# Four corner matmuls for z, B and C in a vision tower's scan projection

## The chip, the cores and the metric

The kernel runs on one core of a Trainium2 chip as a single launch. The metric is device microseconds (us). TensorE (PE) does the matmuls, VectorE (DVE) and ScalarE (ACT) the elementwise work, GpSimd (POOL) issues transfers and scatters here, and SyncE (SP) issues the large loads.

## What is computed

```python
# tokens: 64 patches of 28x28x3 per image, 128 images, projected to 128, plus a class token
h = tok(x)                                    # (128, 65, 128)
# selective scan over each image's 65 tokens, on the layer-normed h
v, hs = split(swapaxes(ln(h) @ in_proj_w.T))   # 64 channels each
v, hs = silu(conv3(v)), silu(conv3(hs))
dt, Bm, Cm = split(hs.T @ hs_proj_w.T, [8, 16])  # 8, 8 and 8 columns
delta = softplus(dt @ dt_proj_w.T + 2 * dt_proj_b)
y = scan(hs, delta, -exp(A_log), Bm, Cm) + hs * D_param   # 8 states
h = h + concat(v, y) @ out_proj_w.T
# mixture of 6 experts, each token to its best one: gelu(x @ w1[e]) @ w2[e], gated
h = h + moe(ln(h))
```

## The kernel before

The 128 images are worked in G = 16 chunks of eight. The partitions 0 to 63 hold the 64 channels of the first four images of a chunk (half 0), the partitions 64 to 127 those of the other four (half 1); FW = 4 x 65 = 260 columns. Everything is f32. `psB`, `psZ`, `psO` and `psR` are PSUM tensors of their own.

The loop over periods c = 0 to 15 is the same on each engine, and each engine's order of work is written out by hand. In period c, TensorE runs the 18 k-tiles of the token matmul of chunk c (`tok_ktile`, L391, 512 columns each, and in even periods the remainder for two chunks at L405), and between them small matmuls of earlier chunks: `front` (L437, L442) and `variance` (L450) of chunk c - 1, `out_proj` (L477) and `rows` (L485) of chunk c - 3, and ahead of k-tile 13 `project` (L462, L463) of chunk c - 1. `project` reads the silu output `u` (`vu`, 128 x 260) and makes two products: `psB` (32 x 260), B and C of both halves, with a weight `lhs_bc` of 128 x 32, and `psZ` (128 x 260), the input of softplus, with `lhs_z`, 128 x 128. Both weights are block diagonal: `lhs_bc` has its columns 0 to 15 in the rows of half 0 and 16 to 31 in those of half 1, `lhs_z` has two blocks of 64 x 64.

ScalarE's `bc_and_z` waits for both, copies `psB` to `bcs` (L664), then makes from `psZ` what softplus needs (L665 to L670); VectorE finishes `delta` (`softplus`, L931 to L940), and ScalarE makes the decays `dA` (L679). GpSimd's `store_bc` writes `bcs` to the scratch tensor `bcd` in DRAM (L1225); `spread_b` and `spread_c` wait for that and read it back to all partitions in eight copies (`bcr`, L1234), which VectorE's `inputs` (L867) and `times_c` (L873) use one period and two periods later. From k = 11 on, GpSimd also scatters nine rows' worth of tokens per chunk behind the copies (L1207; 32 scatters of batch 0 over the chunks 11 to 14), once VectorE has made their slots. VectorE's `evacuate` (L858) turns the token matmul of a chunk into `hb`, for which `front` waits. SyncE's `batch_there(0)` (L319) waits for all scatters of batch 0 before it loads rows for the experts. After the loop come the last chunks' stages, mixed with the expert steps (`expert_step`, L520 to L558). On ScalarE the copies and normalised rows stand ahead of `bc_and_z` of chunk 15.

Of the kernel before, what the change touches and what calls it, by code (L numbers as in the profile page):

```python
# [7 lines left out]
ACT = mybir.ActivationFunctionType  # L8
# [14 lines left out]
CH = D // 2  # L23
# [10 lines left out]
FW = HB * L  # L34
# [39 lines left out]
def tower(nc, x_main, x_rem, w_main, w_rem, early, late, w1, w2, consts, out):  # L74
    ctx = ExitStack()
    with ctx:
        def sb(name, shape, dt=F32):
            return ctx.enter_context(nc.sbuf_tensor(name, shape, dt))

        def sem(name):  # L80
            return ctx.enter_context(nc.semaphore(name))
# [24 lines left out]
        lhs_z = sb("lhs_z", [128, D])  # L106
        lhs_bc = sb("lhs_bc", [128, 32])
# [13 lines left out]
        vh = sb("vh", [128, 2, HB, L + 2])  # L121
        cv = sb("cv", [128, 2, HB, L])
        vu = sb("vu", [128, 3, 2, FW])
        bcs = sb("bcs", [32, FW])
        zb = sb("zb", [128, FW])
        eb = sb("eb", [128, FW])
        lnb = sb("lnb", [128, FW])
# [35 lines left out]
        psZ, psB, psO, psR = ps[2:6]  # L163

        xsd = nc.dram_tensor("expert_scratch", [(E * RB + 1) * XR, RW], F32).ap()
        bcd = nc.dram_tensor("bc_scratch", [2, 32, FW], F32).ap()
# [64 lines left out]
        s_zbc = sem("s_zbc")  # L231
        s_bc_out = sem("s_bc_out")
        s_bcw = sem("s_bcw")
# [147 lines left out]
        def _(pe):  # L381
# [72 lines left out]
            def project(k):  # L454
                pe.wait_ge(s_silu, k + 1)
                if k == 0:
                    pe.wait_ge(s_late, 1)
                else:
                    pe.wait_ge(s_zo, k)
                    pe.wait_ge(s_bc_out, k)  # L460
                u = vu[:, k % 3, 1, :]
                pe.matmul(psB[0:32, 0:FW], lhs_bc[:, :], u, start=True, stop=True)  # L462
                pe.matmul(psZ[:, 0:FW], lhs_z[:, :], u, start=True, stop=True).then_inc(s_zbc, 1)  # L463

            def out_proj(k):
                pe.wait_ge(s_zy, k + 1)
# [94 lines left out]
            for c in range(G):  # L561
                for t in range(KT):
                    if c == 0 and t == 9:
                        setup_1()
                    if c == 0 and t == 14:
                        setup_2()
                    if t == 2 and live(c - 1):
                        front(c - 1)
                    if t == 5 and live(c - 1):
                        variance(c - 1)  # L570
                    if t == 7 and live(c - 3):
                        out_proj(c - 3)
                    if t == 13 and live(c - 1):
                        project(c - 1)
                    if t == 14 and live(c - 3):
                        rows(c - 3)
                    if t == 17 and c == ROUTE_AT:
                        ranks(0, c - 2)
                    tok_ktile(c, t)
            front(G - 1)  # L580
            variance(G - 1)
            out_proj(G - 3)
            rows(G - 3)
            project(G - 1)
            turn_rows(0)
            turn_rows(1)
# [21 lines left out]
        def _(act):  # L608
# [50 lines left out]
            def bc_and_z(k):  # L659
                act.wait_ge(s_zbc, k + 1)  # L660
                if k >= 1:
                    act.wait_ge(s_bcw, 16 * k)
                    act.wait_ge(s_delta, k)
                nc.scalar.activation(bcs[:, :], psB[0:32, 0:FW], ACT.Copy).then_inc(s_bc_out, 1)  # L664
                nc.scalar.activation(eb[:, :], psZ[:, 0:FW], ACT.Abs, bias=b2col)  # L665
                nc.scalar.activation(zb[:, :], psZ[:, 0:FW], ACT.Identity, bias=b2col)
                nc.scalar.drain()
                nc.scalar.activation(eb[:, :], eb[:, :], ACT.Exp, scale=-1.0)
                nc.scalar.drain()
                nc.scalar.activation(lnb[:, :], eb[:, :], ACT.Ln, bias=onecol).then_inc(s_zo, 1)  # L670
# [76 lines left out]
            for c in range(G):  # L747
                if c == ROUTE_AT:
                    route_rstd(0, c - 3)
                if live(c - 1):  # L750
                    rstd(c - 1)
                if live(c - 3):
                    class_columns(c - 3)
                if live(c - 1):
                    silu_tables()
                    silu(c - 1)
                    log_exp_tables()
                    bc_and_z(c - 1)
                if c == ROUTE_AT:
                    route_exp(0)  # L760
                if live(c - 3):
                    copy_rows(c - 3)
                if live(c - 1):
                    decay(c - 1)
# [7 lines left out]
            norm_rows(0)  # L772
            norm_rows(1)
            bc_and_z(G - 1)
            route_exp(1)
            xp_out(0)
# [425 lines left out]
        @block.gpsimd  # L1202
        def _(pool):
            last_token = nc.gpsimd.to_reg(B * L - 1)

            def scatter(b, t):
                nc.gpsimd.indirect_dma_start(out=xsd, out_offset=bass.IndirectOffsetOnAxis(ap=slot[:, t:t + 1], axis=0),  # L1207
                                             in_=hrow[:, t, :], in_offset=None).then_inc(s_scat[b], 16)

            def store(a):  # L1210
                pool.wait_ge(s_ys, a + 1)
                for t in range(2):
                    nc.gpsimd.nop(nofuse=True)
                    x = xs_sb[:, a % NU, t, :]
                    nc.gpsimd.indirect_dma_start(out=out.rearrange("b l d -> (b l) d"),  # L1215
                                                 out_offset=bass.IndirectOffsetOnAxis(ap=x[:, O_TK:O_TK + 1].bitcast(I32), axis=0),
                                                 in_=ys_sb[:, a % NY, t, :], in_offset=None, bounds_check=last_token,
                                                 oob_is_err=False).then_inc(s_add[a % NU], 16)

            def store_bc(k):  # L1220
                pool.wait_ge(s_bc_out, k + 1)
                if k >= 2:
                    pool.wait_ge(s_bin[k % 2], 64 * (k // 2))
                    pool.wait_ge(s_cin[k % 2], 64 * (k // 2))
                nc.gpsimd.dma_start(bcd[k % 2], bcs[:, :]).then_inc(s_bcw, 16)  # L1225

            def spread(k, kind, landed):


                for part in range(2):  # L1230
                    for half in range(2):
                        j, p = (2 * half + kind) * NS, CH * half + 32 * part
                        src = bcd[k % 2, j:j + NS, :].rearrange("(o g j) f -> o g (j f)", o=1, g=1)
                        nc.gpsimd.dma_start(bcr[p:p + 32, k % 2, kind * NS * FW:(kind + 1) * NS * FW],  # L1234
                                            src.broadcast_to([8, 4, NS * FW])).then_inc(landed, 16)

            def spread_b(k):
                pool.wait_ge(s_bcw, 16 * (k + 1))
                if k >= 2:
                    pool.wait_ge(s_dbu, k - 1)  # L1240
                spread(k, 0, s_bin[k % 2])

            def spread_c(k):
                if k >= 2:
                    pool.wait_ge(s_hc, k - 1)
                spread(k, 1, s_cin[k % 2])


            first_rows = list(range(*BATCH[0]))
            deal = [0, 9, 18, 27, len(first_rows)]  # L1250
            for k in range(G):
                store_bc(k)
                spread_b(k)
                spread_c(k)
                if k == ROUTE_AT:
                    pool.wait_ge(s_slots, 1)
                if ROUTE_AT <= k < ROUTE_AT + 4:
                    for t in first_rows[deal[k - ROUTE_AT]:deal[k - ROUTE_AT + 1]]:
                        scatter(0, t)
            for b in range(1, LAST):  # L1260
                pool.wait_ge(s_slots, b + 1)
                for t in range(*BATCH[b]):
                    scatter(b, t)
            for a in range(NXT):
                store(a)
                if a == 10:
                    pool.wait_ge(s_slots, LAST + 1)
                    for t in range(*BATCH[LAST]):
                        scatter(LAST, t)
# [62 lines left out]
```

## Time and profile before

| | |
|---|---|
| median of three timed runs | 590.42 us (588.5 to 593.85) |
| the profiled execution | 587.1 us, its span 585.3 us |
| TensorE busy | 529.7 us, 91% |
| VectorE, ScalarE, GpSimd busy | 383.1, 260.7, 234.1 us |
| mean granted TensorE clock | 0.958 |

Busy time is what an engine's instructions cover; matmul ends are modelled, so starts are the more reliable. Each f32 matmul stands in the profile as two weight loads and two matmul records. The granted clock is TensorE's: 1.00 is 2.4 GHz and 0.50 is 1.2 GHz. The chain of work that ended last is followed back from the last instruction, at each step to what released it.

### The profile page before, as it was taken

What the parts mean: (1) busy time and instruction counts of PE and PEld (TensorE: products, weight loads), DVE (VectorE), ACT (ScalarE), POOL (GpSimd) and SP (SyncE); (2) the same over time, 40 slices, a digit from 0 to 9 for tenths busy, and PEclk for the clock granted to TensorE, in tenths of its full rate; (3) what the DMA queues carried; (4) which work ended last, traced back from release to release, by engine and by line L of the source; (5) the groups of instructions that cost most, each with busy time, mean ns of one, the idle gap of its engine ahead of it and who ended that gap; (6) DMA issues with size and microseconds to landing.
All of it is one profiled execution on the core that took longest, in us unless ns stands there. A gap on an engine that the chain in (4) does not pass through costs nothing.

```text
span 585.3 us, 7275 instructions
## 1 busy us (share of the span) xinstructions
PE 529.7 (91%) x1961; PEld 300.0 (51%) x1961; DVE 383.1 (65%) x811; ACT 260.7 (45%) x517; POOL 234.1 (40%) x289
## 2 busy tenths in 40 slices
PE   5799999999999999999989799657999897999980
PEld 2334444444444434434434244335788786888870
DVE  1122889989889879889998798969774632233220
ACT  0115454544444445445344353557544543444530
POOL 0003023113113023023064758618877777544452
PEclk9899999999999999999999899956999999999996
DMA  8968997897897997997978886457556678777620
GB/s 339 370 216 279 380 348 276 325 334 276 324 345 269 328 350 247 352 331 262 338 291 263 300 265 232 164 153 257 162 174 184 186 209 201 224 208 197 183 75 0
DMA packets 54761, 149.48 MB, mean 255 GB/s; under 512 B 12720, under 2 KB 25235, under 8 KB 50624
## 3 DMA queue, kind: packets, MB, share of 16 engines
q1 hardware_dynamic: 38320, 103.75, 53.8%
q0 software_dynamic: 15264, 43.50, 20.7%
q10 hardware_dynamic: 1136, 1.76, 0.8%
q8 instruction: 16, 0.26, 0.2%
q14 instruction: 25, 0.20, 0.1%
HBM read 138.58 MB, written 11.10 MB: 256 GB/s over the span
## 4 chain that ended last, share of the span: by engine, by line
PE 61%; POOL 9%; issue 8%; DVE 7%; DMA 6%; ACT 2%; DVEq 2%; SPq 2%; ACTq 1%; POOLq 0%
PE ps L391 29%; PE ps_up L535 9%; PE ps L547 9%; POOL expert_scratch L1207 6%; DMA par<-late 3%; DVEq L806 2%; POOL bcr L1234 2%; DMA bc_scratch<-bcs 2%; PE ps_up L442 2%; PE ps L485 2%; PE ps L477 2%; PE ps_up L437 2%; PE ps L520 1%; PE ps L405 1%; PE ps L463 1%
## 5 line engine op out<-in xcount | busy, mean ns | idle before, releaser
L391 PE MATMUL ps<-ring,wt 128*128 128x512 f32 x576 | 270.1, 609 | 6.0 <-DMA wt<-w_main 6.0
L391 PEld LDWEIGHTS ps<-ring,wt 128*128 128x128 f32 x576 | 105.6, 193 | 129.5 <-issue 122.6
L1225 POOL DMA_DIRECT2D bc_scratch<-bcs x16 | 8.7, 543 | 229.4 <-ACT bcs L664 229.4
L1215 POOL DMA_INDIRECT tokens_out<-ys,ring x76 | 74.0, 973 | 48.3 <-DVE ys L1118 31.2
L1207 POOL DMA_INDIRECT expert_scratch<-hrow,slot x65 | 83.0, 1277 | 22.4 <-issue 19.2
L1234 POOL DMA_DIRECT2D bcr<-bc_scratch x128 | 68.2, 563 | 40.9 <-DMA bc_scratch<-bcs 40.8
L535 PE MATMUL ps_up<-wt,ring 128*128 128x256 f32 x304 | 76.9, 399 | 4.5 <-ACT ring L734 2.4
L1118 DVE SCALAR_TENSOR_TENSOR ys<-ps,ring 128x128 f32<-128x128 f32 x76 | 23.1, 345 | 76.9 <-PE ps L558 76.6
L925 DVE TENSOR_TENSOR_SCAN dB<-dA,dB 128x2080 f32<-128x2080 f32 x16 | 71.9, 4492 | 1.5
L547 PE MATMUL ps<-ring 128*128 128x256 f32 x304 | 72.3, 381 | 0.3 <-ACT wt L742 0.3
L679 ACT ACTIVATE dA<-delta,acol 128x256 f32<-128x256 f32 x128 | 52.8, 495 | 33.0 <-DVE delta L937 33.0
L535 PEld LDWEIGHTS ps_up<-wt,ring 128*128 128x128 f32 x304 | 57.7, 200 | 12.2 <-issue 4.4
L547 PEld LDWEIGHTS ps<-ring 128*128 128x128 f32 x304 | 58.1, 192 | 8.6 <-issue 0.6
L734 ACT ACTIVATE ring<-ps_up 128x1024 f32<-128x1024 f32 x38 | 38.8, 1022 | 49.1 <-PE ps_up L535 49.1
L879 DVE TENSOR_TENSOR dB<-dB 128x1040 f32<-128x1040 f32 (+2 forms) x48 | 37.9, 790 | 4.2 <-issue 0.5
L867 DVE TENSOR_TENSOR dB<-du,bcr 128x2080 f32<-128x2080 f32 x16 | 37.2, 2325 | 1.5
L873 DVE TENSOR_TENSOR dB<-dB,bcr 128x2080 f32<-128x2080 f32 x16 | 37.2, 2325 | 1.5
L643 ACT ACTIVATE rs<-ps_up,epsc 128x256 f32<-128x256 f32 x16 | 7.6, 473 | 58.0 <-PE ps_up L450 58.0
L894 DVE TENSOR_TENSOR vh<-ps_up,rs 128x256 f32<-128x256 f32 x32 | 12.0, 417 | 30.0 <-ACT rs L645 30.0
L909 DVE SCALAR_TENSOR_TENSOR cv<-vh,par,cv 128x260 f32<-128x260 f32 x64 | 28.5, 487 | 2.4
L651 ACT ACTIVATE vu<-cv 128x520 f32<-128x520 f32 x16 | 10.2, 638 | 41.3 <-DVE cv L909 41.3
L616 ACT ACT_TABLE_LOAD x18 | 23.1, 1283 | 6.3 <-issue 6.0
(168 smaller groups left out, 523.3 us busy)
## 6 DMA issues: line engine op xcount, KB each, us to landing
ring<-x_main SPq DMA_DIRECT2D x96, 768.0 KB, 6.0
bcr<-bc_scratch POOLq DMA_DIRECT2D x128, 260.0 KB, 6.8
ring<-w SPq DMA_DIRECT2D x76, 256.0 KB, 3.1
ring<-expert_scratch SPq DMA_DIRECT2D x38, 138.0 KB, 2.9
ring_rem<-x_rem SPq DMA_DIRECT2D x16, 96.0 KB, 10.0
tokens_out<-ys,ring POOLq DMA_INDIRECT x76, 3.1
wt<-w_main ACTq DMA_DIRECT2D x6, 192.0 KB, 9.3
expert_scratch<-hrow,slot POOLq DMA_INDIRECT x65, 4.9
```

The costliest lines, as they stand in the source:

```text
L391: m = pe.matmul(psT[c % 2][:, :], wt[:, t, :], ring[:, t // SK, (t % SK) * CW:(t % SK + 1) * CW], start=(t == 0 and c % 2 == 0), stop=last)
L535: m = pe.matmul(ps_up[:, c * XR:c * XR + XR], w1e[:, b % NW, c * 128:c * 128 + 128], xe[:, b % 2, :], start=True, stop=True)
L547: m = pe.matmul(psDn[:, 0:XR], w2e[:, b % NW, c * 128:c * 128 + 128], hid[:, b % 2, c, :], start=(c == 0), stop=(c == 3))
L679: i = nc.scalar.activation(by_image(by_state(dA[:, k % 2, :])[:, n, :], L)[:, :, 1:L], by_image(delta[:, :], L)[:, :, 1:L], ACT.Exp, scale ...
L734: nc.scalar.activation(hid[:, b % 2, :, :], ps_up[:, :].rearrange("p (c f) -> p c f", c=4), ACT.Gelu).then_inc(s_hid, 1)
L867: nc.vector.tensor_tensor(by_state(dB[:, :]), du[:, :].rearrange("p (o f) -> p o f", o=1).broadcast_to([128, NS, FW]), by_state(bcr[:, k % ...
L873: nc.vector.tensor_tensor(dB[:, :], dB[:, :], bcr[:, k % 2, NS * FW:2 * NS * FW], ALU.mult).then_inc(s_hc, 1)
L879: nc.vector.tensor_tensor(dB[:, 0:w * FW], dB[:, 0:w * FW], dB[:, w * FW:2 * w * FW], ALU.add)
L925: nc.vector.tensor_tensor_scan(dB[:, :], dA[:, k % 2, :], dB[:, :], 0.0, ALU.mult, ALU.add).then_inc(s_scan, 1)
L1207: nc.gpsimd.indirect_dma_start(out=xsd, out_offset=bass.IndirectOffsetOnAxis(ap=slot[:, t:t + 1], axis=0), in_=hrow[:, t, :], in_offset=No ...
L1215: nc.gpsimd.indirect_dma_start(out=out.rearrange("b l d -> (b l) d"), out_offset=bass.IndirectOffsetOnAxis(ap=x[:, O_TK:O_TK + 1].bitcast( ...
L1234: nc.gpsimd.dma_start(bcr[p:p + 32, k % 2, kind * NS * FW:(kind + 1) * NS * FW], src.broadcast_to([8, 4, NS * FW])).then_inc(landed, 16)
```

## The change

`project` makes four matmuls instead of two: for each half one with 64 rows and 16 columns for B and C and one with 64 rows and 64 columns for z. B and C of half 0 go to the partitions 64 to 79 of `psB`, those of half 1 to the partitions 0 to 15, so each of the four matmuls has one corner of 64 by 64 of the array. `bcs` grows to 80 partitions, ScalarE copies it in two parts (16 partitions each), GpSimd stores it with two transfers, and the waits on `s_bcw` count 32 for a chunk instead of 16.

```diff
--- before.py
+++ after.py
@@ -121,7 +121,7 @@
         vh = sb("vh", [128, 2, HB, L + 2])
         cv = sb("cv", [128, 2, HB, L])
         vu = sb("vu", [128, 3, 2, FW])
-        bcs = sb("bcs", [32, FW])
+        bcs = sb("bcs", [CH + 16, FW])
         zb = sb("zb", [128, FW])
         eb = sb("eb", [128, FW])
         lnb = sb("lnb", [128, FW])
@@ -459,8 +459,12 @@
                     pe.wait_ge(s_zo, k)
                     pe.wait_ge(s_bc_out, k)
                 u = vu[:, k % 3, 1, :]
-                pe.matmul(psB[0:32, 0:FW], lhs_bc[:, :], u, start=True, stop=True)
-                pe.matmul(psZ[:, 0:FW], lhs_z[:, :], u, start=True, stop=True).then_inc(s_zbc, 1)
+
+                for half in range(2):
+                    r, q = slice(CH * half, CH * half + CH), CH - CH * half
+                    pe.matmul(psB[q:q + 16, 0:FW], lhs_bc[r, 16 * half:16 * half + 16], u[r, :], start=True, stop=True)
+                    m = pe.matmul(psZ[r, 0:FW], lhs_z[r, r], u[r, :], start=True, stop=True)
+                m.then_inc(s_zbc, 1)
 
             def out_proj(k):
                 pe.wait_ge(s_zy, k + 1)
@@ -659,9 +663,11 @@
             def bc_and_z(k):
                 act.wait_ge(s_zbc, k + 1)
                 if k >= 1:
-                    act.wait_ge(s_bcw, 16 * k)
+                    act.wait_ge(s_bcw, 32 * k)
                     act.wait_ge(s_delta, k)
-                nc.scalar.activation(bcs[:, :], psB[0:32, 0:FW], ACT.Copy).then_inc(s_bc_out, 1)
+                for q in (CH, 0):
+                    i = nc.scalar.activation(bcs[q:q + 16, :], psB[q:q + 16, 0:FW], ACT.Copy)
+                i.then_inc(s_bc_out, 1)
                 nc.scalar.activation(eb[:, :], psZ[:, 0:FW], ACT.Abs, bias=b2col)
                 nc.scalar.activation(zb[:, :], psZ[:, 0:FW], ACT.Identity, bias=b2col)
                 nc.scalar.drain()
@@ -1222,7 +1228,9 @@
                 if k >= 2:
                     pool.wait_ge(s_bin[k % 2], 64 * (k // 2))
                     pool.wait_ge(s_cin[k % 2], 64 * (k // 2))
-                nc.gpsimd.dma_start(bcd[k % 2], bcs[:, :]).then_inc(s_bcw, 16)
+                for half in range(2):
+                    q = CH - CH * half
+                    nc.gpsimd.dma_start(bcd[k % 2, 16 * half:16 * half + 16, :], bcs[q:q + 16, :]).then_inc(s_bcw, 16)
 
             def spread(k, kind, landed):
 
@@ -1235,7 +1243,7 @@
                                             src.broadcast_to([8, 4, NS * FW])).then_inc(landed, 16)
 
             def spread_b(k):
-                pool.wait_ge(s_bcw, 16 * (k + 1))
+                pool.wait_ge(s_bcw, 32 * (k + 1))
                 if k >= 2:
                     pool.wait_ge(s_dbu, k - 1)
                 spread(k, 0, s_bin[k % 2])
```

## Rows read from the trace of the kernel before

**Rows 1.** The page's part 1, TensorE: busy us, share of the span, instructions.
```profile
PE 529.7 (91%) x1961; PEld 300.0 (51%) x1961; DVE 383.1 (65%) x811; ACT 260.7 (45%) x517; POOL 234.1 (40%) x289
```

**Rows 2.** Stretches: window, length, busy by engine, clock, DMA share, GB/s.
```profile
205.96:250.70 44.74, 44.74 (x145) 19.52 (x145) 39.15 (x63) 21.37 (x45) 8.69 (x17) 1.00 0.86 315
250.70:297.32 46.62, 46.07 (x151) 20.48 (x151) 43.22 (x85) 21.77 (x48) 11.59 (x23) 1.00 0.83 300
297.32:349.54 52.22, 46.80 (x145) 19.73 (x144) 45.23 (x92) 22.08 (x46) 30.87 (x34) 0.97 0.86 287
...
328.07:331.48 3.41, 3.41 (x11) 0.80 (x10) 3.32 (x2) 1.21 (x3) 3.09 (x2) 0.50 0.89 356
379.30:406.60 27.30, 16.42 (x48) 11.01 (x49) 20.98 (x51) 18.25 (x39) 13.54 (x14) 0.50 0.67 209
```

**Rows 3.** Chain of work that ended last, 222 to 405: start, us, what.
```profile
231.68 1.01 PE ps_up L442 x8
232.69 2.77 PE ps L391 x6
...
237.96 1.06 PE ps L477 x8
...
250.77 1.08 PE ps L405 x4
...
252.72 2.32 DVE dB L873
...
303.38 2.33 POOL expert_scratch L1207
```

**Rows 4.** Timeline of TensorE and VectorE: start, us, what, [idle before, releaser].
```profile
302.49 1.13 PE L437 MATMUL ps_up<-hb,cen 128*128 128x512 f32 x2 [2.13 <-DVE hb L858]
...
327.79 1.84 PE L437 MATMUL ps_up<-hb,cen 128*128 128x512 f32 x2 [3.26 <-DVE hb L858]
...
350.72 0.75 DVE L858 SCALAR_TENSOR_TENSOR hb<-ps,par 128x512 f32<-128x512 f32 x1 [0.16 <-PE ps L405]
...
385.86 1.08 PE L462 MATMUL ps<-vu,lhs_bc 128*32 128x260 f32 x2
```

**Rows 5.** Timeline of ScalarE and GpSimd around the stores.
```profile
318.31 0.57 POOL L1225 DMA_DIRECT2D bc_scratch<-bcs  x1 [3.71 <-ACT bcs L664]
...
367.37 0.38 ACT L664 ACTIVATE bcs<-ps 32x260 f32<-32x260 f32 x1 [3.01 <-PE ps L463]
367.65 0.45 ACT L665 ACTIVATE eb<-ps,par 128x260 f32<-128x260 f32 x1
...
368.04 0.56 POOL L1225 DMA_DIRECT2D bc_scratch<-bcs  x1 [1.73 <-ACT bcs L664]
...
390.59 0.88 ACT L714 ACTIVATE wt<-ring 128x128 f32<-128x128 f32 x2 [2.37 <-DMA ring<-expert_scratch]
391.37 0.36 ACT L664 ACTIVATE bcs<-ps 32x260 f32<-32x260 f32 x1
```

**Rows 6.** Waits of SyncE's queue: total us, times, longest us.
```profile
SPq L319 <- DMA expert_scratch<-hrow,slot: 34.0, 1, 34.0
```

**Rows 7.** Timeline of TensorE's weight loads, the token matmul after L442.
```profile
143.13 0.30 PEld L391 LDWEIGHTS ps<-ring,wt 128*128 128x128 f32 x2 [0.39 <-issue]
143.66 0.19 PEld L391 LDWEIGHTS ps<-ring,wt 128*128 128x128 f32 x1 [0.24 <-issue]
144.09 0.19 PEld L391 LDWEIGHTS ps<-ring,wt 128*128 128x128 f32 x1 [0.24 <-issue]
```

**Rows 8.** Timeline of TensorE's matmuls around one `project`, chunk 5.
```profile
154.81 0.63 PE L462 MATMUL ps<-vu,lhs_bc 128*32 128x260 f32 x2
155.37 0.70 PE L463 MATMUL ps<-vu,lhs_z 128*128 128x260 f32 x2
155.91 1.02 PE L391 MATMUL ps<-ring,wt 128*128 128x512 f32 x2
156.77 1.08 PE L485 MATMUL ps<-iw,h2T 128*128 128x134 f32 x8
```

## The prediction

> **What bounds the kernel now.** I read the page first, then the chain of work that ended last, then the stretches, and last the timeline of TensorE around the lines that change. The page says that TensorE (PE) is busy for 91% of the span, [rows 1]; from about 400 us on these are the experts' matmuls, which the change does not touch. The table by stage splits the chunk part: two periods of the loop (205.96 to 250.70) take 44.74 us and PE is busy in all of it; the next two take 46.62 with 46.07 busy; the two after that 52.22 with 46.80 busy [rows 2]. The chain of waits says the same in another way: up to 250.77 it consists of PE pieces without a gap, then it passes to VectorE (DVE), whose order has the routing of batch 0 in it, then to the scatters of GpSimd (POOL) [rows 3]. So ten periods (c = 1 to 10), with the projections of chunks 0 to 9 in them, are pure PE time: what `project` costs there counts in full. In periods 11 to 13 VectorE is late with `hb` (L858), and PE waits for it, 2.13 us ahead of chunk 12's front and 3.26 ahead of chunk 13's [rows 4]; the projections of chunks 10, 11 and 12 lie ahead of these waits, and 5.4 us of waiting is more than the three can cost below. In period 14 (from 327.79) DVE waits for PE again (0.16 us at 350.72) [rows 4], and in period 15 the result goes by ScalarE (ACT) at 367.37 to POOL's store at 368.04 [rows 5], then to the copies into `bcr` and the last scatters of batch 0, for which SyncE (SP) waited 34.0 us [rows 6]; the rows they allow are read, and ACT normalises them before it copies chunk 15 at 391.37 [rows 5]. I therefore count `project` twelve times (chunks 0 to 9, 13, 14), take chunks 10 to 12 as absorbed and chunk 15 as hidden, since its matmuls start at 385.86 and ACT stands before its rows until after 390.59 [rows 4, 5].
>
> **How a pass is priced.** Each f32 matmul is two weight loads and two matmul records, here called passes. Weight loads of the token matmul follow each other every 0.43 us, the time of a pass of 512 columns [rows 7]; 260 columns then take 0.217 and 256 take 0.214. Three prices come on top wherever the shape of the weights (rows by columns of the array) changes. (a) The first load after a change is not made ahead: at 143.13 the next follows after 0.53 instead of 0.43, so 128 columns cost 0.10 to 0.11. (b) The pass before a change is followed late: the stretch at 232.69 holds six passes, 2.57 us, and takes 2.77, of which 0.10 is (a) and 0.09 to 0.10 is this second price; I call it the emptying. (c) Smaller weights make (a) smaller: 128 by 32 from 154.81 to 155.37 takes 0.56, which is 0.433 of passes, 0.09 of emptying and 0.03 of load [rows 3, 7, 8]; 128 by 64, between 32 and 128 columns, I put at 0.055. Against that stands the gain of shapes under 128: L442 (128 by 64) runs eight passes of 256 columns in 1.01 us and L477 (64 by 128) in 1.06, where one after another they would need 1.71. Two tiles run side by side there [rows 3].
>
> **The change, part by part.** Today `project` is 0.56 (L462) plus 0.54 (L463), 1.10 us, and the token matmul after it pays nothing, as it has L463's shape: from 155.91 two passes take 0.86 [rows 8]. After it, `project` stands between two changes of shape whatever it holds, so the token matmul behind pays (a), 0.107. The emptying ahead of it is paid before and after.
>
> What the eight new passes cost hangs on whether the four matmuls share a shape. The projections of z have 64 rows and 64 columns, those of B and C 64 rows and 16 columns. The trace shows that a weight of 32 columns is not taken as part of a larger shape: L462 pays the emptying on the way out to L463 although it starts in the same corner. A weight of 16 columns will hardly be put into a wider class than one of 32. Then the order B, z, B, z changes shape at each step, nothing overlaps, and each matmul empties the array: two times 0.433 + 0.02 + 0.094 = 0.55 for B (load between nothing and L462's 0.03), two times 0.433 + 0.054 + 0.094 = 0.58 for z, and 0.107 behind, 2.37 us. That is 1.27 more than 1.10. This is the value I take. Its bounds: at the least the emptying between different small shapes costs nothing, 2.37 less three times 0.094, +0.99; at the most each matmul exposes a load of the 128-column size as well, +1.27 + 0.25 = about +1.5.
>
> A rule stands beside it, which the sum doesn't need: the Trainium skill, TensorEngine Tiling (Array Packing), section Tiling Modes, says that changing the tiling mode, and not merely the tile, drains the engine, and lists 64×64 and 64×32 as separate configurations. By that rule +1.27 holds; if only overlapping tiles had to wait, it would be -0.39 (the second case below). The stalls at 154.81 and 155.37 agree with the rule, but every change in the trace has 128 by 128 on one side, and that overlaps everything.
>
> ACT copies twice 16 partitions instead of once 32. The copy of 32 partitions takes 0.38 and the next instruction starts 0.28 after it; that one has 128 partitions, the same 260 columns, and takes 0.45 [rows 5]. So fewer partitions save little, and I add 0.3 to each `bc_and_z`. In the loop ACT is busy 21.37 of 44.74 us [rows 2] and waits for PE, so this is hidden, except where the chain passes: chunk 14, and chunk 15, whose copy at 391.37 heads the chain to the last decays. Together +0.6.
>
> POOL issues two stores instead of one, 0.56 us each [rows 5], half the bytes in each. The second is issued half a microsecond later and takes at most what the one does, so the copies into `bcr` start 0.5 later. In the loop POOL is busy 8.69 of 44.74 [rows 2] and has a period of slack before `inputs` reads; with the nine scatters ahead of them the stores of chunks 12 and 14 still wait 3.71 and 1.73 us for ACT [rows 5], so only chunk 14 counts, the last ahead of the scatters that SP waits for: +0.5. For chunk 15 the store is behind ACT, and `inputs` of that chunk is a long way behind in DVE's order: nothing. The waits `s_bcw` at 32 are met long before; no queue is moved.
>
> Sum: 12 x 1.27 = 15.2, plus 0.6, plus 0.5, is 16.3. Against it, one stretch of half clock (328.07 to 331.48, granted clock 0.50, so about 1.7 us lost) follows PE's longest wait, 3.26 us [rows 2, 4]. With PE later that wait shrinks to about 2, and the fall may not come; after the next ones (from 379.30) nothing changes. I take half of 1.7 off: +15.5. The profiled execution took 587.1 (span 585.3 and 1.8 around it): 602.6 by the profile. The median of the three timed runs stands 3.3 above the profiled one, so the same sum on the median gives 605.9. I say 605.
>
> **The other ways it can go.** First, not slower: the four corners are disjoint, and if the array runs B's 16 columns beside z's 64, all four matmuls go at once. Their eight passes then take two slots, 0.433, plus 0.054, 0.02 for the starts, 0.094, and 0.107 behind: 0.71, or 0.39 less than today. 12 x 0.39 = 4.7 gained, 1.1 given back on ACT and POOL: -3.6, 583.5 by the profile, 587 as a median, a change of -0.6%. For it speak L442 and L477, where two tiles do run together, and that no two corners write the same partitions of the same PSUM tensor; against it that no rows show two different small shapes at once. What decides is the count of shapes: over 0.3 us of stall per `project` eats all of the gain. Faster by over 1% would need 6 us, more than 12 x 0.39 gives even with nothing given back; only a favourable draw of the runs would show it.
>
> Second, half of it: only two matmuls run together, B and z of one half, as in L442. Four slots, 0.867 + 0.054 + 0.094 + 0.107 = 1.12, no different from 1.10; with ACT and POOL +1.4, 588.5 by the profile, 592 as a median.
>
> Third, that the later periods absorb the loss too: if VectorE's stretch (251 to 327) bounded periods 14 and 15 as well, chunks 13 and 14 would count nothing and the first sum falls to 12.7 + 1.1, 601 or 604. It lies within the first case's range.
>
> **How the numbers follow.** The changes of shape: 0.65, own range 598 to 611 (12 x 0.99 + 1.1 - 1.7 = +11.3 above 587.1, and 12 x 1.5 + 1.1 = +19.1 above the median, with 1.5 for the spread of the runs). All four at once: 0.25. Two at once: 0.10. As the first case alone leaves 0.35 outside, the range goes down to 586, within the spread of the second case, and ends at 611. About 1% is what a measurement of this kernel can tell from no change. Slower by over 1%: 0.65, the first case. Within 1%: 0.30. Faster by over 1%: 0.05, a lucky draw of the second.
>
> **What the profile of the changed kernel would show.** By my case, the four matmuls stand apart in PE's timeline, about 0.55 and 0.58 us from one start to the next, each with the weight load's idle time of a change before it; two periods take 44.74 + 2.5 = 47.3 us with PE busy throughout. All four starting within some 0.03 us, and two periods of 43.96, would refute it; 44.8 would be the half. The waits of L437 for `hb` should shrink to below 1 and about 2 us. ACT should have 32 copies of 0.36 to 0.38 us and POOL 32 stores. The prediction is wrong most of all if 16 and 64 columns count as one shape, and in its size if periods 11 to 13 do not absorb (then 3 x 1.27 more, 609).

## The result and the profile after

The changed kernel takes 601.96 us as the median of four runs (601.29 to 604.04), the kernel before 590.93 us beside it (588.5 to 593.85). The ratio is 1.0179 with a 95% interval of 1.0124 to 1.0234: slower by about 11 us. The forecast was 605 us and slower.

The profiled execution took 604.04 us (span 602.2), the longest of its four. This is the page of the changed kernel, parts 1, 2 (the granted clock in 40 slices), 4 and 5 (busy us, mean ns of one, idle before):

```profile
PE 550.5 (91%) x2025; PEld 302.7 (50%) x2025; DVE 384.0 (64%) x811; ACT 267.0 (44%) x533; POOL 242.7 (40%) x305
...
PEclk9899999999999999999999999955999899899996
...
PE 68%; DVE 9%; issue 6%; DMA 5%; DVEq 3%; ACT 2%; SPq 2%; POOL 2%; ACTq 1%; POOLq 0%
...
L1233 POOL DMA_DIRECT2D bc_scratch<-bcs x32 | 16.7, 526 | 246.4 <-ACT bcs L669 246.4
...
L669 ACT ACTIVATE bcs<-ps 16x260 f32<-16x260 f32 x32 | 12.1, 377 | 52.7 <-PE ps L466 52.5
```

TensorE's busy time rose by 20.8 us beside [rows 1], GpSimd's by 8.6 and ScalarE's by 6.3. Only the first of these lies on the path, as the stretches show. These are two periods of the loop, then the next two, then the two after that (the same stretches as in [rows 2], each from one remainder matmul L405 to the next), and four stretches that show the clock:

```profile
215.90:263.00 47.10, 47.10 (x153) 19.66 (x152) 39.39 (x64) 22.12 (x48) 10.60 (x21) 1.00 0.79 298
263.00:311.29 48.29, 48.29 (x160) 20.71 (x159) 44.50 (x89) 22.57 (x51) 10.58 (x21) 1.00 0.79 289
311.29:361.56 50.27, 47.67 (x153) 19.58 (x152) 44.16 (x90) 22.84 (x49) 33.21 (x39) 1.00 0.82 301
...
328.07:331.48 3.41, 3.37 (x12) 0.93 (x11) 3.23 (x4) 2.28 (x4) 0.00 (x0) 1.00 0.97 359
393.44:420.74 27.30, 17.74 (x51) 10.73 (x48) 20.41 (x50) 18.17 (x39) 14.04 (x14) 0.50 0.67 215
471.94:475.36 3.42, 3.04 (x7) 2.52 (x8) 1.90 (x10) 0.87 (x3) 2.51 (x4) 0.50 0.63 170
509.49:516.32 6.83, 5.92 (x15) 4.85 (x16) 1.72 (x6) 1.50 (x2) 4.88 (x6) 0.50 0.74 210
```

Two periods take 47.10 us instead of 44.74, so 1.18 more each, and TensorE is busy in all of it. The next stretch is 1.67 longer than before and the third 1.95 shorter: there the loop is not TensorE's alone, and the half-clock stretch of before (328.07 to 331.48 in [rows 2]) does not occur; the clock stands at 1.00 from 24.8 us up to 393.44. The cause of the longer period stands in the timeline of TensorE's matmuls around one `project` (chunk 5), which answers to [rows 8], and in that of its weight loads:

```profile
161.16 0.61 PE L465 MATMUL ps<-vu,lhs_bc 64*16 64x260 f32 x2
161.69 0.65 PE L466 MATMUL ps<-vu,lhs_z 64*64 64x260 f32 x2
162.27 0.61 PE L465 MATMUL ps<-vu,lhs_bc 64*16 64x260 f32 x2
162.81 0.65 PE L466 MATMUL ps<-vu,lhs_z 64*64 64x260 f32 x2
163.39 1.12 PE L391 MATMUL ps<-ring,wt 128*128 128x512 f32 x2
164.35 0.85 PE L489 MATMUL ps<-iw,h2T 128*128 128x134 f32 x6
```

```profile
161.15 0.11 PEld L465 LDWEIGHTS ps<-vu,lhs_bc 64*16 64x16 f32 x2 [0.76 <-issue]
161.69 0.19 PEld L466 LDWEIGHTS ps<-vu,lhs_z 64*64 64x64 f32 x2 [0.43 <-issue]
162.27 0.11 PEld L465 LDWEIGHTS ps<-vu,lhs_bc 64*16 64x16 f32 x2 [0.39 <-issue]
162.81 0.19 PEld L466 LDWEIGHTS ps<-vu,lhs_z 64*64 64x64 f32 x2 [0.43 <-issue]
```

The four matmuls start 0.53, 0.58, 0.54 and 0.58 us apart, with no overlap between them, and no weight load is made while the matmul ahead of it streams. From 161.16 to 163.39 are 2.23 us, and the token matmul's two passes take 0.96 (163.39 to 164.35) instead of 0.86 in [rows 8]: 2.33 for what took 1.10. The corners are disjoint and yet none of them works beside another.

### The profile page after: what moved, and what is told of

The parts are those of the page before. It is cut to its first block, busy times and chain, and to the rows that moved or that the text cites. A ratio compares the mean times of both kernels' runs of the same rounds, so it can differ in the third digit from the quotient of the medians.

```text
span 602.2 us, 7435 instructions
## 1 busy us (share of the span) xinstructions
PE 550.5 (91%) x2025; PEld 302.7 (50%) x2025; DVE 384.0 (64%) x811; ACT 267.0 (44%) x533; POOL 242.7 (40%) x305
## 4 chain that ended last, share of the span: by engine, by line
PE 68%; DVE 9%; issue 6%; DMA 5%; DVEq 3%; ACT 2%; SPq 2%; POOL 2%; ACTq 1%; POOLq 0%
PE ps L391 33%; PE ps_up L539 10%; PE ps L551 9%; DMA par<-late 3%; DVEq L812 3%; PE ps L466 2%; PE ps L465 2%; PE ps_up L442 2%; PE ps L481 2%; PE ps_up L437 2%; PE ps L489 2%; PE ps L405 1%; DVE dB L885 1%; PE ps_up L450 1%; DVE dB L873 1%
## 5 line engine op out<-in xcount | busy, mean ns | idle before, releaser
L391 PEld LDWEIGHTS ps<-ring,wt 128*128 128x128 f32 x576 | 104.3, 192 | 134.5 <-issue 128.5
L1233 POOL DMA_DIRECT2D bc_scratch<-bcs x32 | 16.7, 526 | 246.4 <-ACT bcs L669 246.4
L539 PE MATMUL ps_up<-wt,ring 128*128 128x256 f32 x304 | 79.0, 407 | 4.4 <-ACT ring L740 2.5
L539 PEld LDWEIGHTS ps_up<-wt,ring 128*128 128x128 f32 x304 | 59.2, 205 | 12.6 <-issue 5.0
L669 ACT ACTIVATE bcs<-ps 16x260 f32<-16x260 f32 x32 | 12.1, 377 | 52.7 <-PE ps L466 52.5
```

The source lines that it names most:

```text
L391: m = pe.matmul(psT[c % 2][:, :], wt[:, t, :], ring[:, t // SK, (t % SK) * CW:(t % SK + 1) * CW], start=(t == 0 and c % 2 == 0), stop=last)
L539: m = pe.matmul(ps_up[:, c * XR:c * XR + XR], w1e[:, b % NW, c * 128:c * 128 + 128], xe[:, b % 2, :], start=True, stop=True)
```

## Experiments

Theory, called shapes here: every step between weights of different shapes (64 by 16 is one, 64 by 64 another) empties the array and exposes the next weight load; tiles of one shape run together. Rivals: the number of instructions costs, the four corners cannot run at once, or the loss is that of the copies and stores.

**One shape for all four.** The changed kernel with the weights of B and C padded with zeros to 64 columns.

```diff
-pe.matmul(psB[q:q + 16, 0:FW], lhs_bc[r, 16 * half:16 * half + 16], u[r, :], start=True, stop=True)
+pe.matmul(psB[q:q + CH, 0:FW], lhs_bc[r, half, :], u[r, :], start=True, stop=True)   # lhs_bc [128, 2, 64]
```

> The changed kernel with one edit: the weights of B and C are padded with zeros from 16 to 64 columns, so that all four matmuls of project have the shape 64 by 64. Number of matmuls, corners, copies and stores stay as in the changed kernel. Theory of the shapes (each step between weights of different shapes costs a stall of 0.09 us, exposes the next weight load and lets nothing overlap): with one shape all four matmuls start within some 0.03 us of each other, project with what it leaves to the token matmul takes 0.71 us instead of 2.34, two periods of the loop take about 43.96 us instead of 47.10, and the kernel takes about 0.6% less than the kernel before (587 beside 590.9). Rival, the number of instructions costs (eight passes and eight weight loads instead of four) or four corners cannot run at once: project stays at over 2 us, two periods at 47.1, time about 602. Second rival, only two tiles run at a time: 1.12 us, two periods 44.8, time about 592.

Measured: 589.08 us, ratio to before 0.9973 (0.9935 to 1.001). Its timeline of TensorE's matmuls around chunk 5's `project`:

```profile
153.87 0.43 PE L465 MATMUL ps<-vu,lhs_bc 64*64 64x260 f32 x1
153.88 0.43 PE L466 MATMUL ps<-vu,lhs_z 64*64 64x260 f32 x1
153.88 0.43 PE L465 MATMUL ps<-vu,lhs_bc 64*64 64x260 f32 x1
153.89 0.43 PE L466 MATMUL ps<-vu,lhs_z 64*64 64x260 f32 x1
154.14 0.38 PE L465 MATMUL ps<-vu,lhs_bc 64*64 64x260 f32 x1
154.15 0.38 PE L466 MATMUL ps<-vu,lhs_z 64*64 64x260 f32 x1
154.15 0.38 PE L465 MATMUL ps<-vu,lhs_bc 64*64 64x260 f32 x1
154.16 0.38 PE L466 MATMUL ps<-vu,lhs_z 64*64 64x260 f32 x1
154.47 1.12 PE L391 MATMUL ps<-ring,wt 128*128 128x512 f32 x2
```

Eight passes in 0.60 us: all four first passes start within 0.02 us, and so do the second ones. The program computes more (48 columns of zeros in each B), and is about 2% faster than the changed kernel (0.9973 beside 1.0179, both against before). Both rivals fall: the number of instructions is the same, and four corners do run at once. The rule of the Trainium skill weighed in the prediction (TensorEngine Tiling (Array Packing), Tiling Modes) is borne out here: only the number of columns differs between the two kernels, and `project` takes 2.23 us with two shapes and 0.60 with one. Two things missed: two periods take 44.36 us, not 43.96, and the interval of the ratio contains 1, so the 0.6% less than before did not show. See below.

**Order B, B, z, z.** The changed kernel with both B matmuls first.

```diff
 for half in range(2):
     pe.matmul(psB[q:q + 16, 0:FW], ...)
+for half in range(2):
     m = pe.matmul(psZ[r, 0:FW], ...)
```

> The changed kernel with only the order of the four matmuls in project changed: B of half 0, B of half 1, then z of half 0, z of half 1 (before: B, z, B, z). Weights keep 16 and 64 columns. Theory of the shapes: two changes of shape inside project fall away, the two B run together (0.54 us), then the two z (0.58), and 0.107 is left to the token matmul: 1.23 us, so two periods of the loop take about 45.0 us (before 44.74, changed 47.10) and the kernel about +2.5 us against before, 593. Rival, the number of instructions: the order changes nothing, 47.1 and 602. Rival, disjoint corners always overlap: nothing to gain from the order either.

Measured: 593.45 us, ratio 1.0059 (1.0026 to 1.0092); two periods 44.92 us. The timeline of TensorE's matmuls:

```profile
155.72 0.61 PE L465 MATMUL ps<-vu,lhs_bc 64*16 64x260 f32 x4
156.26 0.66 PE L468 MATMUL ps<-vu,lhs_z 64*64 64x260 f32 x4
156.85 1.13 PE L391 MATMUL ps<-ring,wt 128*128 128x512 f32 x2
```

Four passes of B take 0.54, what two took before, and four of z 0.59. The same instructions in another order cost 1.13 us instead of 2.23. So it is the step between shapes, and what the padding adds to the story is only that it joins B and z too.

**Copies and stores alone.** The kernel before with a second copy of 16 partitions and two stores.

```diff
+nc.scalar.activation(spare[:, :], psB[0:16, 0:FW], ACT.Copy)
 nc.scalar.activation(bcs[:, :], psB[0:32, 0:FW], ACT.Copy).then_inc(s_bc_out, 1)
-nc.gpsimd.dma_start(bcd[k % 2], bcs[:, :]).then_inc(s_bcw, 16)
+for half in range(2):
+    q = 16 * half
+    nc.gpsimd.dma_start(bcd[k % 2, q:q + 16, :], bcs[q:q + 16, :]).then_inc(s_bcw, 16)
```

> The kernel before with only the copies and stores of the change: ScalarE makes a second copy of 16 partitions by 260 columns (into a spare buffer) ahead of the copy of psB, and GpSimd stores bcs in two transfers of 16 partitions each. The matmuls are those of before. Theory: hidden in the loop, two periods stay at 44.74 us, and at the end +0.3 us for chunk 14's copy, +0.5 for its second store, +0.3 for chunk 15's copy: about +1.1 us (0.2%). Rival, the loss of the change comes from the copies and stores, because ScalarE delays delta and GpSimd the scatters: +11 us (602).

Measured: 592.19 us, ratio 1.0016 (0.9976 to 1.0055), a difference that the runs do not tell from nothing; two periods 44.75 us. The rival of +11 us falls. In its trace the way from the last chunk's front to the experts' first up matmul is 20.8 us (375.57 to 396.34), in before 20.5 (374.21 to 394.66).

**Wide B.** The kernel before with the weight of B and C padded from 32 to 128 columns.

```diff
-pe.matmul(psB[0:32, 0:FW], lhs_bc[:, :], u, start=True, stop=True)
+pe.matmul(psB[:, 0:FW], lhs_bc[:, :], u, start=True, stop=True)   # lhs_bc [128, 128]
```

> The kernel before with one edit: the weight of B and C is padded with zeros from 32 to 128 columns, so both matmuls of project have the shape of the token matmul. Same number of matmuls, one copy and one store. Theory of the shapes: both stalls (0.09 us each) and the exposed loads (0.03 and 0.107) go, project takes its four passes, 0.87 us instead of 1.10, and the token matmul ahead of it is no longer followed late: 0.32 us less per period, two periods about 44.1 us, time about 12 x 0.32 = 3.8 us less than before (587). Rival, the stall belongs to the wait for silu or to the small matmul itself, not to the shape: 44.74 and no change; or wider weights cost a longer load: a little slower.

Measured: 590.84 us, ratio 0.9982 (0.9945 to 1.0018). Its timeline of TensorE's matmuls:

```profile
154.06 0.60 PE L462 MATMUL ps<-vu,lhs_bc 128*128 128x260 f32 x2
154.50 0.60 PE L463 MATMUL ps<-vu,lhs_z 128*128 128x260 f32 x2
154.93 1.02 PE L391 MATMUL ps<-ring,wt 128*128 128x512 f32 x2
```

`project` takes 0.87 us instead of 1.10, as expected: a matmul of 128 columns is cheaper than one of 32 in this place. But again two periods take 44.43 instead of the expected 44.1, and the time is not apart from that of before: the 3.8 us less did not show.

**Chunks 10 to 12.** The changed kernel, with B padded to 64 columns in these three chunks alone.

```diff
+if 10 <= k <= 12:
+    pe.matmul(psB[q:q + CH, 0:FW], lhs_bc[r, half, :], u[r, :], start=True, stop=True)
+else:
+    pe.matmul(psB[q:q + 16, 0:FW], lhs_bc[r, half, 0:16], u[r, :], start=True, stop=True)
```

> The changed kernel, with mixed shapes (16 and 64 columns) in all chunks but 10, 11 and 12, whose B and C weights are padded to 64 columns, so that these three projections cost 0.71 instead of 2.34 us. Theory (in those three periods VectorE is late with hb and TensorE waits for it, so what project costs there is absorbed): time as that of the changed kernel, 602, within 1 us. Rival, every project counts: 3 x 1.6 = 4.9 us less, 597.

Measured: 605.99 us, ratio 1.027 (1.0221 to 1.0319): nothing is gained by it. In the trace the last chunk's front (chunk 15) starts at 387.00, in the changed kernel at 387.28: 4.9 us less of matmul time moved it by 0.3. This is where they went, in the timeline of TensorE, the fronts of chunks 11, 12 and 13, first in the changed kernel:

```profile
290.00 1.02 PE L437 MATMUL ps_up<-hb,cen 128*128 128x512 f32 x2
...
314.81 1.12 PE L437 MATMUL ps_up<-hb,cen 128*128 128x512 f32 x2 [0.48 <-DVE hb L864]
...
340.17 1.12 PE L437 MATMUL ps_up<-hb,cen 128*128 128x512 f32 x2 [2.08 <-DVE hb L864]
```

and then in this experiment:

```profile
289.54 1.12 PE L437 MATMUL ps_up<-hb,cen 128*128 128x512 f32 x2 [0.94 <-DVE hb L868]
314.86 2.07 PE L437 MATMUL ps_up<-hb,cen 128*128 128x512 f32 x2 [2.53 <-DVE hb L868]
...
339.89 1.13 PE L437 MATMUL ps_up<-hb,cen 128*128 128x512 f32 x2 [1.86 <-DVE hb L868]
```

TensorE waits for VectorE's `hb` instead: 5.33 us in the three waits, where the changed kernel waits 2.56. Most of the rest went into the clock. Behind the wait of 2.53 us the granted clock is 0.50 from 314.86 to 318.30, which costs about 1.7 us, and the changed kernel has no such stretch there. As the front of chunk 13 still waits 1.86 us for `hb`, that time would have been waited otherwise. That the kernel is even some 4 us above the changed one is not explained; it was measured beside other runs of before, and the two intervals touch.

**Where the gain goes.** `project` became 0.39 us shorter with one shape and 0.32 with the wide B, so two periods should have lost 0.78 and 0.64; they lost 0.38 and 0.31, half of it. The timeline of TensorE in three kernels, the front of two chunks that follow each other; first before:

```profile
208.84 1.02 PE L437 MATMUL ps_up<-hb,cen 128*128 128x512 f32 x2
230.55 1.12 PE L437 MATMUL ps_up<-hb,cen 128*128 128x512 f32 x2
```

then with one shape:

```profile
207.10 1.02 PE L437 MATMUL ps_up<-hb,cen 128*128 128x512 f32 x2
228.83 1.12 PE L437 MATMUL ps_up<-hb,cen 128*128 128x512 f32 x2 [0.29 <-DVE hb L865]
```

and in the changed kernel:

```profile
218.78 1.02 PE L437 MATMUL ps_up<-hb,cen 128*128 128x512 f32 x2
241.69 1.05 PE L437 MATMUL ps_up<-hb,cen 128*128 128x512 f32 x2
```

Each second period has no remainder matmul and is the shorter one. It took 21.71 us before and 21.73 with one shape, although `project` in it is 0.39 shorter; only the longer period gave back its 0.39. The changed kernel's took 22.91. What holds it at 21.7 is the way from a front on TensorE by ScalarE's `rs` to VectorE, which then works without a pause up to the next `hb`. Before, VectorE has waited 1.85 us for `rs` when it starts at 215.34, 6.50 us after the front, and it is busy from there to the end of `hb` at 230.50, 15.16 us. With one shape the same two parts take 6.50 us (207.10 to 213.60) and 15.17 (to 228.77). Two ways lie within about 0.1 us of each other there: lengthening TensorE's counts in full, shortening it counts in one period of two.

**What stands behind the loop.** The wide B reached the last chunk's front 3.9 us earlier than before (370.36 against 374.21), and its experts started 0.85 us later (395.51 against 394.66). Not all of the 3.9 us is the gain of the shapes. At the front of chunk 13 it is 1.9 us (325.93 against 327.79); the next period takes 24.63 us before, with the half clock from 328.07, and 22.71 with the wide B, whose half clock falls from about 301.8 to 305, ahead of a wait for `hb`. Of the four traces whose matmuls are those of before up to there, three have the stretch near 328 to 333 (before, copies alone, and deal alone below) and one has not (z first below), and there the period takes 23.02 us: some 1.6 of the 3.9 us hang on where the clock falls, and not on the shapes alone.

The first idea was GpSimd's order, in which the last five scatters of batch 0 stand behind chunk 14's copies; GpSimd reached its stores of chunks 13 and 14 too late there to wait for ScalarE at all, where in before it waited 1.8 and 1.7 us. These 3.5 us are the most that an earlier TensorE could gain on this way. And the nine scatters ahead of chunk 14's store took 16.0 us with the wide B (353.50 to 369.50) and 12.8 before (353.53 to 366.30): two of them took 2.45 and 4.21 us, where most take 0.96 (before, one took 2.25); the cause of that is open. So the scatters were dealt otherwise, in before and in the wide version, and with one shape, one copy and one store:

```diff
-deal = [0, 9, 18, 27, len(first_rows)]
+deal = [0, 9, 18, 32, len(first_rows)]
```

> The kernel before with only the deal of GpSimd's scatters changed: of the 32 scatters of batch 0, chunks 11 and 12 issue nine each as before, chunk 13 issues fourteen (before nine), chunk 14 none (before five). So the last five stand ahead of chunk 14's store and copies instead of behind them. Theory (the chain from the loop to the experts passes through GpSimd's order: store of chunk 14, its landing, eight copies, five scatters, then SyncE reads rows): the last scatter is issued about 372 instead of 382 us, the copy of chunk 15 on ScalarE is no longer held by rows until 391 but by its own matmuls (387.5), so the kernel takes about 3 to 4 us less than before (-0.6%). Rival, the copies of chunk 14 come later by 4.6 us and hold VectorE, which gives it all back: no change or slower.

> The kernel before with both the wide weight of B and C (128 columns, as in the run e4_wide_b) and the changed deal of the scatters (as in e5_deal). In e4_wide_b TensorE reached the last chunk's front 3.9 us earlier than before, but the experts began 0.8 us later, with GpSimd never idle from 340 to 378 us. Theory (GpSimd's order took the gain): with the deal the gain of the wide weight comes on top, about 3 us less than e5_deal and 6 to 7 less than before (-1.1%). Rival, the gain was lost in the clock or in VectorE: e7 is no faster than e5_deal.

> Four corner matmuls of one shape (weights of B and C padded to 64 columns, as in e1_same_shape), but with one copy of 80 partitions on ScalarE and one store of 80 rows (the scratch tensor holds 80 rows), and the changed deal of the scatters. Theory: project costs 0.71 us instead of 0.87 in the wide version and leaves the emptying of 0.09 ahead of it, so two periods stay at 44.35 beside 44.43, and without the second copy and store the time equals e7_wide_deal within 1 us. Rival, corners have a cost of their own (two copies and stores were the reason why e1_same_shape was no faster): then it is clearly apart from e7.

Measured: deal alone 591.72 us, ratio 1.0024 (0.9991 to 1.0057); wide and deal 591.67, 1.0003 (0.9963 to 1.0044); one shape, one copy, one store and deal 590.81, 1.0 (0.9971 to 1.003). None is faster. The idea was half right: the last scatter was issued at 375.05 instead of 381.61, but the read of the rows then took longer. This is the chain of work that ended last with the deal changed (start, us, what), from that scatter's landing to the experts:

```profile
375.05 3.81 DMA expert_scratch<-hrow,slot
...
382.80 8.65 DMA ring<-expert_scratch
```

It took 2.69 us in before (from 387.87). With the deal changed it starts while the eight copies of chunk 14 (issued 379.60 to 384.07) are under way, and lands at 391.46, 0.9 us later than in before (390.56).

The second idea was ScalarE's order, in which these rows stand ahead of chunk 15's copy.

```diff
 copy_rows(G - 3)
+bc_and_z(G - 1)
 norm_rows(0)
 norm_rows(1)
-bc_and_z(G - 1)
```

> The kernel before with one move on ScalarE after the loop: bc_and_z of chunk 15 (copy of psB and what softplus needs) stands ahead of the two normalised expert rows (norm_rows 0 and 1) instead of behind them. In before its matmuls end at about 388 us, but ScalarE copies at 391.37, because the second row block lands at 390.6. Theory (the end of the chunk part is held by these rows in ScalarE's order, whatever TensorE gains earlier): the copy of chunk 15 starts at about 388.3, its decays some 3 us earlier, the experts' first up matmuls 2 to 3 us earlier: -0.4%. Rival, the expert rows and not the decays set the start of the experts: no change.

> As e9_z_first, with the wide weight of B and C (128 columns, as in e4_wide_b). Theory (what the wide weight gains in the loop was lost behind the rows): now the gain of the loop, 3.8 us at the last front, reaches the experts; 6 us less than before in all, -1.0%. Rival, GpSimd's scatters, which are late in e4_wide_b (never idle from 340 to 378 us), hold the rows and with them the experts: no more than e9_z_first.

> As e10_wide_z_first, with the changed deal of the scatters (nine, nine, fourteen, none, as in e5_deal). Theory: rows and z are both early now, 7 us less than before, -1.2%. Rival, the second row block lands late all the same, behind the eight copies of chunk 14 in the queues (in e5_deal its read took 8.65 us instead of 2.69): as e10.

> The four corner matmuls in one shape (64 by 64, with one copy of 80 partitions and one store), and bc_and_z of chunk 15 ahead of the rows as in e9_z_first, deal of the scatters as before. Theory: as e10_wide_z_first within 1 us, for two periods of the loop take 44.35 beside 44.43. Rival: the larger store (80 rows) costs more in the queues than the corners gain: slower than e10 by over 1 us.

Measured: z first 593.23 us, ratio 1.002 (0.9987 to 1.0053); with wide B 594.16, 1.0072 (1.0043 to 1.0102); with wide B and the deal 590.29, 0.9996 (0.9971 to 1.002); with one shape 594.89, 1.0058 (1.0025 to 1.0092). Two are slower and none is faster: the forecast of 6 to 7 us less was wrong. ScalarE's timeline with wide B and z first shows why:

```profile
384.50 0.38 ACT L664 ACTIVATE bcs<-ps 32x260 f32<-32x260 f32 x1 [1.17 <-PE ps L463]
...
388.68 0.88 ACT L714 ACTIVATE wt<-ring 128x128 f32<-128x128 f32 x2 [2.02 <-DMA ring<-expert_scratch]
397.63 0.88 ACT L714 ACTIVATE wt<-ring 128x128 f32<-128x128 f32 x2 [8.08 <-DMA ring<-expert_scratch]
```

The copy of chunk 15 is 6.9 us earlier than before (384.50 against 391.37 in [rows 5]); with it its eight copies into `bcr` are issued earlier (from 387.22), ahead of the second row block, whose read from 389.24 now takes 8.38 us. With either edit a row block's read meets eight copies of 260 KB each; before, it falls between chunk 14's and chunk 15's. The same holds in all the traces whose chain passes through such a read: in six (the changed deal alone, with wide B and with one shape; z first alone, with wide B and with one shape) it starts while eight copies are being issued and takes 8.25 to 8.78 us, and in the five others (before, changed, one shape, copies alone, wide B) it starts some 17 us after the first of them and takes 2.69 to 2.83. So what the loop gains is lost behind it in two ways, on GpSimd's scatters as they are dealt before, and on slow reads when their order or ScalarE's is changed. With the three edits together the chain passes through one of the copies instead (6.70 us, landing at 386.2), and the profiled span was 583.4 us beside 585.3, but the timed runs show no difference. That the reads are slow because of the copies is argued from their order in these traces; no run took the copies away. One shape and wide B came out within 1 us of each other both with the deal and with z first, as expected.

## Why the prediction was right

- **The case.** The changes of shape (0.65) are what happened. The two runs that differ from the changed kernel by padding or by order alone show it, and the second case is what the padded kernel does: all four within 0.02 us. The time alone would not have told the first case from the third (601 or 604), in which chunks 13 and 14 count nothing, and the range of 586 to 611 holds both. The fronts tell it: against before, chunk 13's is 12.4 us later and chunk 15's 13.1, although before lost about 1.6 us to the half clock between them: some 2.3 us for the two chunks.
- **The price of `project`.** Forecast 0.55, 0.58, 0.55, 0.58 and 0.107 behind, 2.37; measured 0.53, 0.58, 0.54, 0.58 and 0.10, 2.33. The load of 16 columns costs less than the 0.02 assumed. The difference to before is 1.23 us for 1.27 forecast.
- **The period.** Two periods were to take 47.3 us and took 47.10, 1.18 each and not 1.23. The prediction took the loop as pure TensorE time; TensorE's busy time hid that each second period already waited a little for `hb` (at 230.55 of before two passes take 1.12 us instead of 1.02, since the first load was not made ahead). For a loss this mattered 0.1 us in two periods, for a gain it would have mattered half: of the second case's 4.7 us the loop gives only some 2 (with one shape the front of chunk 11 starts at 275.13 against 277.17).
- **Which chunks count.** Chunks 10 to 12 were said to be absorbed, with the waits of the fronts of 12 and 13 shrinking to below 1 and about 2 us; they are 0.48 and 2.08, and the run that takes the price out of these three chunks alone gains nothing: its three waits grow by 2.8 us, and the half clock behind the longest of them takes most of the rest.
- **The half clock.** Half of 1.7 us was taken off, in case the fall at 328 did not come. It did not come, so 0.85 more should have gone. That the shorter wait kept the clock up is not shown: with z first, whose matmuls there are those of before, it did not fall at that place either, and the period took 23.02 us instead of 24.63.
- **Copies and stores.** There are 32 copies of 0.377 us and 32 stores, as forecast. +1.1 us was forecast. From the last front to the experts' first up matmul it is 20.9 us (387.28 to 408.21) beside 20.5, and 20.8 in the run with copies and stores alone: +0.3 to +0.5. This is the one term mis-sized by more than half. The first scatter behind the copies took 2.77 us in before (from 374.72) and 1.97 in the changed kernel (from 388.59): part of the later start went into it.
- **The sum.** Up to the experts the profiled execution of the changed kernel is 13.5 us behind (408.21 against 394.66), 0.4 of it from the first microseconds (the first remainder matmul at 31.85 against 31.48). The forecast was 15.5. The price of a chunk, 0.09 too high, twelve times, makes 1.1; the clock 0.85; the copies about 0.7: together 2.6, where 2.4 were to be explained. A further 3.4 us of the profiled execution lie in the experts (172.8 us from the first to the last up matmul instead of 169.4), where it has two stretches at half clock, 3.42 and 6.83 us, where before has one of 3.4. No run ties these to the change. The timed medians differ by 11.0 us, where the forecast was 605 less 590.4, 14.6. That they differ by over 2 us less than the profiled executions do up to the experts is not explained; the four runs of before spread over 5.35 us.

## What to carry to other kernels

Before splitting a matmul into corners, write down the shape class of each weight and of its neighbours in TensorE's order: each step between classes cost 0.09 us here, plus the load that is no longer made ahead (0.03 us for 32 columns, 0.107 for 128), and small tiles overlap only within one class. Here padding a small weight with zeros to its neighbour's class made `project` shorter on TensorE (0.87 us instead of 1.10, and 0.60 instead of 2.23 for the corners), and grouping matmuls by class was the next best (1.13). This loop, in which TensorE is busy for 100%, took a loss almost in full but only half of a gain: look for the second way through the period, and for the queues behind the loop, before promising anything.

## What the runs showed of the hardware beyond that

- Four tiles of 64 by 64 ran four f32 matmuls of 260 columns in 0.60 us, where two full ones took 0.87 (wide B): the weight loads of all four, 0.13 us each, also ran at the same time.
- A matmul whose weights have 32 columns cost 0.56 us where one of 128 columns, as its neighbours, cost 0.44.
- The read of a row block of 138 KB took 2.69 to 2.83 us in five traces, and 8.25 to 8.78 us in the six where it started while eight copies of 260 KB each were being issued.
- An indirect scatter kept GpSimd busy for 0.96 us mostly, but single ones for 2.45 and 4.21 us (wide B, from 360.01 and 362.76); the cause is open.
